# Moving an attention ahead of a transposed mixing matrix in a software pipeline of four graph layers

## The chip, the cores and the metric

One core of one Trainium2 chip. The metric is the device time of one execution in microseconds (us), lower is better; of several runs the median counts.

## The reference, cut to what matters

The input `x` is 32 samples of 256 nodes by 512 features. Each sample goes through four residual layers on its own; all share one 256x256 matrix `adj`.

```python
h = relu(layernorm(x)); x = x + attention(h, wq0, wk0, adj, bm0)      # layer 0
h = relu(layernorm(x)); x = x + mixing(h, adj, W_lang, W_grav, W_V, W_O)  # layer 1
h = relu(layernorm(x)); x = x + (adj * adj).T @ h + bias              # layer 2
h = relu(layernorm(x)); x = x + attention(h, wq3, wk3, adj, bm3)      # layer 3

def attention(h, wq, wk, wm, bm):     # q, k: one number per feature column
    s = leaky_relu(q[None, :] + k[:, None])
    return relu(wm @ (h @ softmax(s).T) + bm)

def mixing(h, mask, ...):             # K is 256x256
    K = w * row_stochastic(relu(cosine(z_l)) * mask) + (1 - w) * row_stochastic(exp(-d2(z_g)) * mask)
    return K @ (h @ W_V.T) @ W_O.T    # z_l = h W_lang^T, z_g = h W_grav^T, off the diagonal
```

## The kernel before, in words

**Precision.** Every operand of a large matmul is kept as a rounded high part and a low part (`_hi`, `_lo`), and a product is three matmuls, high by high, high by low, low by high (`passes`, lines 360 to 364). ScalarE writes the high part by a copy out of the accumulators, VectorE the low part by a subtraction (`low`, line 844); for attention numerators GpSimd writes a share of the low parts (line 1217).

**Pipeline over samples.** Each engine has its own program: a function `body(b, k, turn)` with the engine's steps of one round, which `steps` (line 285) calls for b = -1 to 33, b = 4 to 29 as a loop of two rounds a turn. A round works on three samples at once: layer 0 and the start of layer 1 of sample b, the rest of layer 1 and the start of layer 2 of sample b-1, the end of layer 2 and layer 3 of sample b-2. The order of an engine's work is the order of the calls in its body, written out by hand; engines meet only by semaphores (`wait_ge`, `then_inc`), and an engine that waits holds up all that stands behind the wait.

**The part of a round that the change touches**, by engine (line of the call in the body):

- TensorE (596 to 646): `values(1, b-1)`, 12 matmuls, the second half of the value product; `turn_mixing(b-1)`, four transposes of the finished mixing matrix K, which wait for VectorE's `k_done`; `attend(1, b-2)`, the second attention (layer 3): 24 matmuls, which wait for the low parts of values and numerators (`pv_lo`, `e_lo_01`, `e_lo_23`), then two matmuls for the row sums, which wait for GpSimd's `e_sum_lo`; `mix`, 12 matmuls in all, K by values, which waits for `kt_lo`; `turn_h(b)`, eight transposes of the normalised features, which wait for `norm_done[1]`; then `z_of` twice (96 matmuls), the features by W_lang and W_grav. Three parts of `mix` stand ahead of `turn_h` and one behind it. In the last round with mixing, b = 32, all of `mix` stands ahead of `attend`.
- VectorE (1142 to 1162): `coefficients`, `value_low(0)`, `scale_gravity` and `mixing_sum` (two instructions each; the second gives `k_done`), `scale_out(0, b)` (first attention's output by the inverse sums), `value_low(1)`, `e_low(1, b-2)`, the residual addition of layer 0 (line 1155), the low part of the turned K (1158), `norm_stats(1)` and `normalise(1)`, between which GpSimd's `deviation(1)` makes the inverse deviation `rstd`.
- ScalarE (798 to 823): `value_high(1)`, `e_high_23(1)`, `biased_relu(0)`, the copy of the turned K (808), `sum_high(1)` (713), `inverse_sums(1)` (a logarithm and an exponential, 739 and 741), the high part of the turned features (821).
- GpSimd (1263 to 1296): `e_low(1)`, three additions of the row sums (1229, 1235, 1237), `sum_low(1)` (1242, waits for ScalarE's `sum_high(1)`), `deviation(1)` (1250, 1255). SP only loads the next sample and stores the finished one.

Of the kernel before, what the change touches and what calls it, by code (L numbers as in the profile page):

```python
# [32 lines left out]
def emit(nc, x, adj, wq0, wk0, bm0, w_lang, w_grav, w_v, w_o, gate, log_sigma, bias2, wq3, wk3, bm3, out):  # L33
# [15 lines left out]
    with ctx:  # L49
# [245 lines left out]
        def exists(e):  # L295

            return not isinstance(e, int) or 0 <= e < B
# [61 lines left out]
        def _(pe):  # L359
# [174 lines left out]
            def turn_mixing(e):  # L534

                pe.wait_ge(k_done, e + 1)
                for t in range(CT):
                    for n in range(CT):
                        last = nc.tensor.transpose(ps_kt[:, t, n * P:(n + 1) * P], mix_l[:, n, t * P:(t + 1) * P],  # L539
                                                   ident[:, :])  # L540
                last.then_inc(kt_done, 1)

            def mix(parts, e):

                pe.wait_ge(kt_lo, e + 1)
                pe.wait_ge(pv_lo[1], e + 1)
                for n, t in parts:
                    last = passes(ps_b[:, n, :], [v[:, t, n * P:(n + 1) * P] for v in k_t],
                                  [v[:, t, :] for v in pv], t == 0, t == CT - 1)
                if parts[-1] == (1, 1):  # L550
                    last.then_inc(kp_done, 1)
# [44 lines left out]
            def body(b, k, turn):  # L596
                if exists(b):
                    project(0, b)
                    spread_keys(0, b)
                    spread_query(0, b)  # L600
                if first(b):
                    turn_weight(1, w_in[0], 1, weight_load[0])
                    for half in range(2):
                        turn_weight(2 + half, w_in[1], half, weight_load[1])
                    weight_product(4, 0)
                    for half in range(2):
                        turn_weight(5 + half, w_in[2], half, weight_load[2])
                if exists(b - 1):
                    grams(b - 1)
                if exists(b - 2):  # L610
                    project(1, b - 2)
                    spread_keys(1, b - 2)
                    spread_query(1, b - 2)
                if exists(b - 1):
                    add_lengths(b - 1)
                    spread_norms(b - 1)
                    values(0, b - 1)
                if exists(b):
                    attend(0, b)
                if first(b):  # L620
                    weight_product(7, 1)
                if exists(b - 1):
                    values(1, b - 1)
                    turn_mixing(b - 1)

                if exists(b - 1) and not exists(b):
                    mix(((0, 0), (0, 1), (1, 0), (1, 1)), b - 1)
                if exists(b - 2):
                    attend(1, b - 2)
                if exists(b - 1) and exists(b):  # L630
                    mix(((0, 0), (0, 1), (1, 0)), b - 1)
                if exists(b):
                    turn_h(b)
                if exists(b - 1) and exists(b):
                    mix(((1, 1),), b - 1)
                if exists(b):
                    if first(b):
                        pe.wait_ge(setup_lo, 6)
                    if later(b - 1):
                        pe.wait_ge(o_scaled[1], b - 1)  # L640
                    elif later(b):
                        pe.wait_ge(pv_lo[1], b)
                    z_of(ps_zl, lang_t, b, zl_done)
                    z_of(ps_zg, grav_t, b, zg_done)
                if exists(b - 1):
                    fixed(b - 1)
# [7 lines left out]
        def _(act):  # L654
# [11 lines left out]
            def weight_high(n):  # L666
                act.wait_ge(setup_pe, n + 2)
                target = ((lang_t[0], w_o_t)[n // 2] if n < 4 else vo_t[0] if n in (4, 7) else grav_t[0])
                nc.scalar.copy(target[:, half_rows(n), :], ps_setup[n][:, :, :]).then_inc(setup_hi, 1)
# [91 lines left out]
            def body(b, k, turn):  # L761
                if first(b):
                    setup()
                    weight_high(0)
                if exists(b):
                    y_high(0, b)
                if first(b):
                    weight_high(1)
                    weight_high(2)
                if exists(b - 2):  # L770
                    h_high(3, b - 2)
                if exists(b):
                    exponentials(0, b)
                if first(b):
                    weight_high(3)
                if exists(b - 2):
                    y_high(1, b - 2)
                if exists(b):
                    e_high_01(0, b)
                if exists(b - 1):  # L780
                    gravity(b - 1)
                if exists(b):
                    e_high_23(0, b)
                if first(b):
                    weight_high(4)
                    weight_high(5)
                    weight_high(6)
                if exists(b - 2):
                    exponentials(1, b - 2)
                if exists(b):  # L790
                    sum_high(0, b)
                if exists(b - 2):
                    e_high_01(1, b - 2)
                if exists(b - 1):
                    value_high(0, b - 1)
                if exists(b):
                    inverse_sums(0, b)
                if exists(b - 1):
                    value_high(1, b - 1)
                if exists(b - 2):  # L800
                    e_high_23(1, b - 2)
                if exists(b):
                    biased_relu(0, b)
                if first(b):
                    weight_high(7)
                if exists(b - 1):
                    act.wait_ge(kt_done, b)
                    nc.scalar.copy(k_t[0], ps_kt).then_inc(kt_hi, 1)
                if exists(b - 2):
                    sum_high(1, b - 2)  # L810
                if exists(b - 1) and not exists(b):
                    h_high(2, b - 1)
                if exists(b - 2):
                    inverse_sums(1, b - 2)
                if exists(b):
                    if later(b):
                        act.wait_ge(pv_done[1], b)
                    for half in range(2):
                        rows = slice(2 * half, 2 * half + 2)
                        act.wait_ge(ht_done[half], b + 1)  # L820
                        nc.scalar.activation(h_t[0][:, rows, :], ps_ht[:, rows, :], ACT.Relu).then_inc(ht_hi[half], 1)  # L821
                if exists(b - 2):
                    biased_relu(1, b - 2)
                if exists(b - 1) and exists(b):
                    h_high(2, b - 1)
                if exists(b):
                    act.wait_ge(zl_done, b + 1)
                    if later(b):
                        act.wait_ge(kp_done, b)
                    nc.scalar.copy(z_l[0][:, :, :], ps_zl).then_inc(zl_hi, 1)  # L830
                if exists(b + 1):
                    h_high(0, b + 1)
                if exists(b):
                    act.wait_ge(zg_done, b + 1)
                    nc.scalar.copy(z_g[0][:, :, :], ps_zg).then_inc(zg_hi, 1)
# [7 lines left out]
        def _(dve):  # L843
# [237 lines left out]
            def body(b, k, turn):  # L1081
# [60 lines left out]
                if exists(b - 1):  # L1142
                    coefficients(b - 1)
                    value_low(0, b - 1)
                    scale_gravity(b - 1)
                    mixing_sum(b - 1)
                if exists(b):
                    scale_out(0, b)
                if exists(b - 1):
                    value_low(1, b - 1)  # L1150
                if exists(b - 2):
                    e_low(1, b - 2)
                if exists(b):
                    dve.wait_ge(o_relu[0], b + 1)
                    nc.vector.tensor_tensor(x_now, x_now, o_buf[:, 0, :, :], ALU.add).then_inc(x1_done, 1)
                if exists(b - 1):
                    dve.wait_ge(kt_hi, b)
                    low(k_t[1], ps_kt, k_t[0]).then_inc(kt_lo, 1)
                if exists(b):
                    dve.wait_ge(x1_done, b + 1)  # L1160
                    norm_stats(1, b, x_now)
                    normalise(1, b, x_now)
                if first(b):
                    weight_low(7)
                if exists(b - 2) and exists(b):
# [157 lines left out]
```

## Time and profile before

| | |
|---|---|
| Runs | 2046.33, 2046.67, 2047.23 us; median 2046.67 |
| Profiled execution | 2046.53 us, span 2044.7 us |
| TensorE busy | 1754.0 us (86%), 10324 matmuls |
| VectorE busy | 1614.3 us (79%) |
| ScalarE, GpSimd busy | 793.4 us (39%), 832.3 us (41%) |
| DMA | mean 19 GB/s |
| TensorE's mean granted clock | 0.938 of full speed |

The span runs from the first to the last instruction of the profiled execution; its own time is 1.8 us longer. In rows of the trace an engine's short name stands ahead of the line: PE is TensorE, DVE VectorE, ACT ScalarE, POOL GpSimd. A row of a timeline gives start, length, engine, line of the kernel, operation, written tile <- read tiles, shape, count, and in brackets the idle time before it and what ended it. Lines 362 to 364 and 846 are helpers, so the tiles tell which step it is: z_l_lo is also the tile of the low value part, z_g that of the turned K. The granted clock is a share of full speed, where 1.00 is 2.4 GHz and 0.50 is 1.2 GHz.

### The profile page before, as it was taken

The numbers are of one execution on the slowest core, as the hardware profiler recorded it, in microseconds if no ns is written. First come the engines' busy times: TensorE is split into PE (matmuls) and PEld (weight loads), VectorE is DVE, ScalarE is ACT, GpSimd is POOL, SyncE is SP. The second block draws the span as 40 slices with busy tenths as digits, with TensorE's granted clock in tenths as the row PEclk, the third lists the DMA queues.
The fourth block names the chain that finished last, engine by engine and source line by source line (L and its number), as shares of the span: only waits on it lengthen the run. The fifth ranks groups of instructions, "written<-read, shape, count | busy, mean of one in ns | idle before, by whom it ended". The sixth has DMA issues, their size and how long they took to land.

```text
span 2044.7 us, 28561 instructions
## 1 busy us (share of the span) xinstructions
PE 1754.0 (86%) x10324; PEld 1524.8 (75%) x10324; DVE 1614.3 (79%) x2780; ACT 793.4 (39%) x1389; POOL 832.3 (41%) x710
## 2 busy tenths in 40 slices
PE   6798888888888898888898888898888898888885
PEld 4677777777777777777787777787777787777773
DVE  5588888887888887888887888877888877888863
ACT  3333344443344443344443344443334443434432
POOL 1233444443444443444443444443444443443433
PEclk9999999999999999999999999999999999999997
DMA  3000000000000000000000000000000000000000
GB/s 103 11 11 21 22 21 12 10 21 21 21 21 10 11 21 21 21 21 6 14 21 21 21 21 2 19 21 21 21 21 0 21 21 21 21 21 1 21 11 21
DMA packets 21939, 38.74 MB, mean 19 GB/s; under 512 B 3089, under 2 KB 3345, under 8 KB 21905
## 3 DMA queue, kind: packets, MB, share of 16 engines
q1 hardware_dynamic: 21904, 38.29, 5.3%
q8 instruction: 21, 0.34, 0.1%
q14 instruction: 14, 0.11, 0.0%
HBM read 21.50 MB, written 16.78 MB: 19 GB/s over the span
## 4 chain that ended last, share of the span: by engine, by line
issue 49%; POOL 29%; DVE 14%; PE 5%; ACT 2%; POOLq 1%; DMA 0%; SPq 0%; DVEq 0%; ACTq 0%
POOL e_sum L1237 5%; POOL e_sum_lo L1242 4%; POOL e_sum L1235 4%; POOL o_buf L1261 4%; POOL rstd L1255 3%; POOL var_eps L1250 2%; POOL x_b L1293 2%; DVE norm L928 2%; POOL e_sum L1229 2%; DVE y_lo L846 2%; DVE q_rel L961 2%; POOL lengths L1270 2%; DVE e_full L974 1%; DVE diag_l L1015 1%; DVE stats L897 1%
## 5 line engine op out<-in xcount | busy, mean ns | idle before, releaser
L1250 POOL TENSOR_TENSOR var_eps<-mean_var,eps_col 128x2 f32<-128x2 f32 x128 | 51.8, 405 | 381.5 <-DVE mean_var L904 378.3
L928 DVE TENSOR_SCALAR norm<-x_a,mean_var,rstd 128x512 f32<-128x512 f32 x128 | 121.9, 993 | 61.8 <-POOL rstd L1255 61.8
L1261 POOL TENSOR_TENSOR o_buf<-o_buf,x_b 128x1024 f32<-128x1024 f32 x32 | 76.5, 2390 | 217.0 <-ACT o_buf L746 217.0
L974 DVE TENSOR_SCALAR e_full<-w_row,exp_s,exp_q 128x512 f32<-128x512 f32 x256 | 161.0, 653 | 3.9 <-ACT w_row L695 3.3
L1220 POOL TENSOR_TENSOR e_lo<-e_full,e_hi 128x512 fp32r<-128x512 f32 (+1 forms) x64 | 117.7, 1839 | 109.8 <-ACT e_hi L704 109.8
L1242 POOL TENSOR_TENSOR e_sum_lo<-e_sum,e_sum_hi 128x512 fp32r<-128x512 f32 x64 | 93.2, 1456 | 148.9 <-ACT e_sum_hi L713 148.9
L539 PE MATMUL ps<-ident,mix_l 128*128 128x128 f32 x128 | 34.7, 424 | 137.6 <-DVE mix_l L1067 137.6
L759 ACT ACTIVATE h_b_hi<-norm 128x1024 fp32r<-128x1024 f32 x64 | 67.9, 1061 | 216.7 <-DVE norm L928 216.7
L362 PE MATMUL ps_a<-e_hi,y_hi 128*128 128x512 f32 x256 | 134.3, 524 | 6.9 <-POOL e_lo L1220 6.9
L539 PEld LDWEIGHTS ps<-ident,mix_l 128*128 128x128 f32 x128 | 22.3, 211 | 151.1 <-DVE mix_l L1067 151.0
L746 ACT ACTIVATE o_buf<-o_buf,bm_col 128x512 f32<-128x512 f32 x128 | 85.4, 718 | 121.9 <-DVE o_buf L1078 121.9
L846 DVE TENSOR_TENSOR e_lo<-e_full,e_hi 128x1024 fp32r<-128x1024 f32 (+1 forms) x96 | 118.3, 1233 | 17.2 <-ACT e_hi L708 17.2
L1270 POOL TENSOR_TENSOR lengths<-lengths,mhalf_col 128x2 f32<-128x2 f32 x32 | 31.3, 979 | 241.8 <-DVE lengths L1009 241.8
L586 PE MATMUL ps_a<-h_t_hi,lang_t_hi 128*128 128x256 f32 x512 | 128.2, 283 | 0.3 <-ACT h_t_hi L821 0.3
L363 PE MATMUL ps_a<-e_lo,y_hi 128*128 128x512 f32 x256 | 128.2, 501 | 0.0
L586 PE MATMUL ps_a<-h_t_hi,lang_t_lo 128*128 128x256 f32 x512 | 128.2, 283 | 0.0
L586 PE MATMUL ps_c<-h_t_hi,grav_t_hi 128*128 128x256 f32 x512 | 127.3, 282 | 0.0
L586 PE MATMUL ps_c<-h_t_hi,grav_t_lo 128*128 128x256 f32 x512 | 127.3, 282 | 0.0
L362 PE MATMUL ps_a<-vo_t_hi,h_t_hi 128*128 128x512 f32 x256 | 105.3, 411 | 22.3 <-DVE y_lo L846 22.3
L364 PE MATMUL ps_a<-e_hi,y_lo 128*128 128x512 f32 x256 | 123.2, 481 | 0.0
L1235 POOL TENSOR_TENSOR e_sum<-e_sum,e_full 128x512 f32<-128x512 f32 x64 | 91.8, 1435 | 72.5 <-DVE e_full L974 69.6
L928 DVE TENSOR_SCALAR norm<-x_b,mean_var,rstd 128x512 f32<-128x512 f32 x128 | 64.2, 544 | 69.7 <-POOL rstd L1255 69.7
(212 smaller groups left out, 6167.3 us busy)
## 6 DMA issues: line engine op xcount, KB each, us to landing
x_a<-in_x SPq DMA_DIRECT2D x32, 512.0 KB, 3.5
out<-o_buf SPq DMA_DIRECT2D x32, 512.0 KB, 3.3
x_b<-in_L_gnn_W_lang SPq DMA_DIRECT2D x1, 1024.0 KB, 6.2
e_full<-in_L_gnn_W_O SPq DMA_DIRECT2D x1, 1024.0 KB, 9.0
o_buf<-in_L_gnn_W_grav SPq DMA_DIRECT2D x1, 1024.0 KB, 11.3
x_a<-in_L_gnn_W_V SPq DMA_DIRECT2D x2, 256.0 KB, 9.6
w_row<-in_adj SPq DMA_DIRECT2D x1, 256.0 KB, 3.6
bias_row<-in_L_gnn_bias SPq DMA_DIRECT2D x1, 256.0 KB, 6.8
```

The costliest lines, as they stand in the source:

```text
L362: nc.tensor.matmul(out, left[0], right[0], start=start, stop=False, skip_group_check=True)
L363: nc.tensor.matmul(out, left[0], right[1], start=False, stop=False, skip_group_check=True)
L364: return nc.tensor.matmul(out, left[1], right[0], start=False, stop=stop, skip_group_check=True)
L586: nc.tensor.matmul(target[:, o, :], part[:, t, :], h_t[0][:, t, :], start=(o % 2 == 0 and t == 0 and part is parts[0]), stop=False, skip_g ...
L846: return nc.vector.tensor_tensor(out_lo, full, hi.bitcast(F32), ALU.subtract)
L928: last = nc.vector.tensor_scalar(norm[:, t, :], x_in[:, t, :], mean_var[:, layer, t, 0:1], rstd[:, layer, t:t + 1], ALU.subtract, ALU.mult)
L974: done = nc.vector.tensor_scalar(e_full[:, n, :], w_row[:, a, :], exp_s[:, a, n:n + 1], exp_q[:, a, n:n + 1], ALU.mult, ALU.max)
L1220: nc.gpsimd.tensor_tensor(e_hl[a][1][:, 0:a + 1, :], e_full[:, 0:a + 1, :], e_hl[a][0][:, 0:a + 1, :].bitcast(F32), ALU.subtract).then_inc ...
L1235: nc.gpsimd.tensor_tensor(total, total, e_full[:, 2, :], ALU.add).then_inc(e_part_sum[a], 1)
L1237: nc.gpsimd.tensor_tensor(total, total, e_full[:, 3, :], ALU.add).then_inc(e_summed[a], 1)
L1242: nc.gpsimd.tensor_tensor(e_sum_hl[1][:, :], e_sum[:, :], e_sum_hl[0][:, :].bitcast(F32), ALU.subtract).then_inc(e_sum_lo[a], 1)
L1261: nc.gpsimd.tensor_tensor(o_buf[:, 1, :, :], o_buf[:, 1, :, :], x_b[:, k, :, :], ALU.add).then_inc(x4_done, 1)
```

## The change

On TensorE `attend(1, b-2)` moves ahead of `turn_mixing(b-1)`, `turn_h(b)` stands between `turn_mixing` and `mix`, and the four parts of `mix` stand together behind it, in all rounds. ScalarE makes `sum_high(1)` and `inverse_sums(1)` ahead of the copy of the turned K. VectorE makes `scale_gravity` behind `e_low(1)`, `mixing_sum` between `norm_stats(1)` and `normalise(1)`, and the low part of the turned K behind `normalise(1)`. GpSimd's and SP's programs stay as they are.

```diff
--- before.py
+++ after.py
@@ -621,18 +621,14 @@
                     weight_product(7, 1)
                 if exists(b - 1):
                     values(1, b - 1)
+                if exists(b - 2):
+                    attend(1, b - 2)
+                if exists(b - 1):
                     turn_mixing(b - 1)
-
-                if exists(b - 1) and not exists(b):
+                if exists(b):
+                    turn_h(b)
+                if exists(b - 1):
                     mix(((0, 0), (0, 1), (1, 0), (1, 1)), b - 1)
-                if exists(b - 2):
-                    attend(1, b - 2)
-                if exists(b - 1) and exists(b):
-                    mix(((0, 0), (0, 1), (1, 0)), b - 1)
-                if exists(b):
-                    turn_h(b)
-                if exists(b - 1) and exists(b):
-                    mix(((1, 1),), b - 1)
                 if exists(b):
                     if first(b):
                         pe.wait_ge(setup_lo, 6)
@@ -803,15 +799,14 @@
                     biased_relu(0, b)
                 if first(b):
                     weight_high(7)
+                if exists(b - 2):
+                    sum_high(1, b - 2)
+                    inverse_sums(1, b - 2)
                 if exists(b - 1):
                     act.wait_ge(kt_done, b)
                     nc.scalar.copy(k_t[0], ps_kt).then_inc(kt_hi, 1)
-                if exists(b - 2):
-                    sum_high(1, b - 2)
                 if exists(b - 1) and not exists(b):
                     h_high(2, b - 1)
-                if exists(b - 2):
-                    inverse_sums(1, b - 2)
                 if exists(b):
                     if later(b):
                         act.wait_ge(pv_done[1], b)
@@ -1142,24 +1137,26 @@
                 if exists(b - 1):
                     coefficients(b - 1)
                     value_low(0, b - 1)
+                if exists(b):
+                    scale_out(0, b)
+                if exists(b - 1):
+                    value_low(1, b - 1)
+                if exists(b - 2):
+                    e_low(1, b - 2)
+                if exists(b - 1):
                     scale_gravity(b - 1)
-                    mixing_sum(b - 1)
-                if exists(b):
-                    scale_out(0, b)
-                if exists(b - 1):
-                    value_low(1, b - 1)
-                if exists(b - 2):
-                    e_low(1, b - 2)
                 if exists(b):
                     dve.wait_ge(o_relu[0], b + 1)
                     nc.vector.tensor_tensor(x_now, x_now, o_buf[:, 0, :, :], ALU.add).then_inc(x1_done, 1)
+                    dve.wait_ge(x1_done, b + 1)
+                    norm_stats(1, b, x_now)
+                if exists(b - 1):
+                    mixing_sum(b - 1)
+                if exists(b):
+                    normalise(1, b, x_now)
                 if exists(b - 1):
                     dve.wait_ge(kt_hi, b)
                     low(k_t[1], ps_kt, k_t[0]).then_inc(kt_lo, 1)
-                if exists(b):
-                    dve.wait_ge(x1_done, b + 1)
-                    norm_stats(1, b, x_now)
-                    normalise(1, b, x_now)
                 if first(b):
                     weight_low(7)
                 if exists(b - 2) and exists(b):
```

## Rows read from the trace of the kernel before

**Rows 1.** Waits of TensorE; columns: us in total, times, longest us

```profile
PE ps L539 <- DVE mix_l L1067: 137.6, 31, 6.0
```

**Rows 2.** TensorE in order of time; start us, us, line, operands, idle before

```profile
1010.59 0.40 PE L364 MATMUL ps_a<-vo_t_hi,h_t_lo 128*128 128x512 f32 x1
1015.37 1.11 PE L539 MATMUL ps<-ident,mix_l 128*128 128x128 f32 x4 [4.38 <-DVE mix_l L1067]
...
1021.19 0.40 PE L362 MATMUL ps_a<-e_hi,y_hi 128*128 128x512 f32 x1
...
1024.21 0.40 PE L486 MATMUL ps<-e_sum_lo,ones_r 128*128 128x512 f32 x1
...
1026.51 1.03 PE L558 MATMUL ps_c<-ident,norm 128*128 128x128 f32 x8
...
1028.08 0.28 PE L586 MATMUL ps_a<-h_t_hi,lang_t_hi 128*128 128x256 f32 x1
...
1044.20 0.39 PE L426 MATMUL ps_c<-wy_hi,h_a_hi 128*128 128x258 f32 x1 [0.78 <-DVE z_g_lo L846]
...
1936.83 1.12 PE L539 MATMUL ps<-ident,mix_l 128*128 128x128 f32 x4 [4.44 <-DVE mix_l L1067]
...
2006.60 1.45 PE L574 MATMUL ps_b<-h_b_lo,w_hi 128*128 128x512 f32 x4 [1.79 <-DVE h_b_lo L935]
```

**Rows 3.** Windows: us, busy by engine, PEclk (granted clock), DMA

```profile
1015.40:1020.90 5.50, 5.50 (x15) 4.51 (x16) 5.50 (x7) 2.33 (x4) 1.57 (x1) 0.50 0.00 0
1056.50:1060.50 4.00, 2.30 (x12) 1.61 (x12) 3.49 (x8) 3.02 (x6) 2.29 (x2) 1.00 0.00 0
...
2007.40:2008.00 0.60, 0.60 (x2) 0.00 (x0) 0.00 (x0) 0.00 (x0) 0.60 (x1) 0.50 0.00 0
```

**Rows 4.** VectorE in order of time, first full round and the round read

```profile
93.49 0.60 DVE L1061 TENSOR_SCALAR mix_g<-mix_g,per_row 128x256 f32<-128x256 f32 x2
94.13 0.88 DVE L1067 SCALAR_TENSOR_TENSOR mix_l<-mix_l,per_row,mix_g 128x256 f32<-128x256 f32 x2
...
1009.65 2.79 DVE L1061 TENSOR_SCALAR mix_g<-mix_g,per_row 128x256 f32<-128x256 f32 x2
1012.48 2.83 DVE L1067 SCALAR_TENSOR_TENSOR mix_l<-mix_l,per_row,mix_g 128x256 f32<-128x256 f32 x2
1015.23 1.21 DVE L1078 TENSOR_TENSOR o_buf<-ps_c,rec 128x1024 f32<-128x1024 f32 x1
...
1016.97 1.21 DVE L846 TENSOR_TENSOR e_lo<-e_full,e_hi 128x1024 fp32r<-128x1024 f32 x1
1018.10 1.21 DVE L1155 TENSOR_TENSOR x_a<-x_a,o_buf 128x1024 f32<-128x1024 f32 x1
1019.23 0.68 DVE L846 TENSOR_TENSOR z_g_lo<-ps,z_g_hi 128x512 fp32r<-128x512 f32 x1
1019.84 1.27 DVE L897 BATCH_NORM_STATS2 stats<-x_a 128x6 f32<-128x512 f32 x2
1021.29 0.25 DVE L904 BATCH_NORM_AGGREGATE mean_var<-stats 128x2 f32<-128x6 f32 x2 [0.19 <-DVE stats L897]
1022.63 1.00 DVE L928 TENSOR_SCALAR norm<-x_a,mean_var,rstd 128x512 f32<-128x512 f32 x2 [1.09 <-POOL rstd L1255]
```

**Rows 5.** GpSimd in order of time, the same round

```profile
1008.60 2.41 POOL L1220 TENSOR_TENSOR e_lo<-e_full,e_hi 128x1024 fp32r<-128x1024 f32 x1 [1.98 <-ACT e_hi L704]
...
1012.37 1.26 POOL L1235 TENSOR_TENSOR e_sum<-e_sum,e_full 128x512 f32<-128x512 f32 x1
1013.71 1.32 POOL L1237 TENSOR_TENSOR e_sum<-e_sum,e_full 128x512 f32<-128x512 f32 x1
1018.88 1.57 POOL L1242 TENSOR_TENSOR e_sum_lo<-e_sum,e_sum_hi 128x512 fp32r<-128x512 f32 x1 [3.85 <-ACT e_sum_hi L713]
```

**Rows 6.** ScalarE in order of time, the same round

```profile
1009.54 0.63 ACT L741 ACTIVATE rec<-rec 128x512 f32<-128x512 f32 x1
...
1011.51 1.05 ACT L708 CAST e_hi<-e_full 128x1024 fp32r<-128x1024 f32 x1
```

More of the change, by code:

```diff
@@ L623, in body @@
                     values(1, b - 1)
-                    turn_mixing(b - 1)
-                if exists(b - 1) and not exists(b):
-                    mix(((0, 0), (0, 1), (1, 0), (1, 1)), b - 1)
                 if exists(b - 2):
                     attend(1, b - 2)
-                if exists(b - 1) and exists(b):
-                    mix(((0, 0), (0, 1), (1, 0)), b - 1)
+                if exists(b - 1):
+                    turn_mixing(b - 1)
                 if exists(b):
                     turn_h(b)
-                if exists(b - 1) and exists(b):
-                    mix(((1, 1),), b - 1)
+                if exists(b - 1):
+                    mix(((0, 0), (0, 1), (1, 0), (1, 1)), b - 1)
                 if exists(b):
@@ L1144, in body @@
                     value_low(0, b - 1)
-                    scale_gravity(b - 1)
-                    mixing_sum(b - 1)
                 if exists(b):
@@ L1152, in body @@
                     e_low(1, b - 2)
+                if exists(b - 1):
+                    scale_gravity(b - 1)
                 if exists(b):
```

## The prediction

> **What bounds the kernel now.** I read the waits first, then the order of one round on each engine. One round is one turn of the loop over samples; the transposes of the mixing matrix start at 1015.37 and, 15 rounds later, at 1936.83 [rows 2], so a round takes 921.46 / 15 = 61.43 us. TensorE is the engine that others wait for, and its largest wait by far is the one of `turn_mixing` for VectorE's `mixing_sum`: 137.6 us in 31 waits [rows 1], 4.4 us a round. All times below are of the round of b around 1010 us.
>
> In that round [rows 2] the last matmul of `values(1)` starts at 1010.59, then TensorE stands for 4.38 us until 1015.37. After it the clock is at its lower level (1.2 GHz): 0.50 over 1015.4 to 1020.9, all of it busy [rows 3], which loses 5.5 / 2 = 2.75 us. So the wait costs about 4.4 + 2.7 us a round. `z_of` starts at 1028.08. A second stall, 0.78 us at 1044.20, is for the low part of z_g.
>
> Why is the mixing sum late? `scale_gravity` takes 2.79 us and `mixing_sum` 2.83 us for two instructions each, where the same pairs took 0.60 and 0.88 us in the first full round at 93.5 us [rows 4]. In that time GpSimd works almost without a gap from 1008.60 to 1015.03 [rows 5]. VectorE's pair at 1012.48 ends at 1015.31, 0.28 us after GpSimd's at 1015.03; the other way round GpSimd's `sum_low` of 1018.88 ends at 1020.45, 1.14 us after VectorE's addition of 1018.10 ends [rows 4, 5]. So on operands that both read from SBUF the two take turns, one instruction each.
>
> **The change, step by step.** No arithmetic, transfer or wait condition is added or removed; no DMA is issued by a moved step, and SP's and GpSimd's queues keep their order. Three orders change, and the working follows them through one round.
>
> *Attention first.* Its first operand, GpSimd's low part, is ready at 1008.60 + 2.41 = 1011.0 [rows 5], so it starts behind `values(1)` at 1011.1. At the full clock a matmul follows the last after (1024.21 - 1021.19) / 13 = 0.232 us [rows 2]. It also needs the low value parts. `scale_out(0)` now starts when the inverse sums end, 1009.54 + 0.63 = 1010.2 [rows 6], takes 1.21 us [rows 4], and the second value part (0.68, as the low part of k_t [rows 4]) follows ScalarE's copy, done about 1011.6 (the products end at 1011.0, and such a copy takes some 0.6): ready at 1012.4. The first 12 matmuls run to 1013.9 with no wait there. The next 12 need VectorE's low part of the numerators. ScalarE's high part ends at 1011.51 + 1.05 = 1012.6 [rows 6]; GpSimd is then in its second addition until 1013.63 [rows 5], so VectorE ends about 1.1 us later (its 1.21 less what it does before the turn), at 1014.7. New stall: 0.85 us; then 12 matmuls to 1017.6.
>
> *Row sums.* GpSimd's last addition gets its turn at 1014.7 and ends at 1015.85; ScalarE's copy (0.63, as the exponential in [rows 6], since it stands ahead of the copy of k_t now) makes 1016.5, and GpSimd asks for `sum_low` at 1016.6. VectorE, which waited out that addition with `scale_gravity`, is through with the pair at about 1016.3 and holds the turn with the residual addition until 1017.5. `sum_low` ends 1.14 later, 1018.6. TensorE waits 1.0 us, and its two sums end by 1019.2, results at 1019.4.
>
> *Mixing sum and normalising.* The statistics take 1.70 us from their start to the end of the aggregation (1019.84 to 1021.54 [rows 4]): 1017.4 to 1019.1. `mixing_sum` now fills VectorE's wait for GpSimd's rstd (1.09 us [rows 4]), 0.88 us: k_t can be turned from 1020.0, a stall of 0.8 us. GpSimd's two small steps share turns with the pair. That cost isn't in the trace; below is 0, above 0.88 if all of the pair comes first. I take 0.2, since they alternate: normalising (1.00 [rows 4]) is from 1020.4 to 1021.4.
>
> *Features, then mixing in one piece.* The turn of the mixing matrix is over at 1020.5; `turn_h` waits to 1021.5 (1.0 us) and takes 0.8 us until the next matmul can start (1.03 with the last one's end [rows 2]). ScalarE has two passes of 0.63 [rows 6] behind the sums, then the copy of k_t: 1021.3. VectorE's low part of k_t comes behind normalising, 1022.1. So when TensorE gets to the mixing at 1022.3 its operands are there; 12 matmuls, 2.8 us, `z_of` at 1025.1. Queued behind that low part are `scale_out(1)` and the low parts of h_t; by 1.21 and 1.3 us they end at 1024.6, before `z_of` asks for them.
>
> *Sum.* 1028.08 - 1025.1 = 3.0 us a round. The stalls remain 0.85 + 1.0 + 0.8 + 1.0 = 3.65 us of 4.38: what is gained is mainly the clock, since no piece is long. The addition of the mixed values, which VectorE did late behind its own queue, now follows the mixing at once; the chain from there to the low part of z_g moves by 3.8 us, and of the stall of 0.78 us I count 0.7 as gone: 3.7 us.
>
> *The clock.* Whether it holds in the new stretch (1.2 us of work between 1017.8 and 1021.5) no row shows. From 1056.5 to 1060.5 TensorE was busy 2.30 of 4.00 us, with stalls, at 1.00; but after the stall of 1.79 us at 2006.60, in the tail, it was at 0.50 by 2007.4 [rows 2, 3]. Cost between 0 and 2.75 us a round; I take 0.3, a fall in one round of nine, for each new stall is nearer to the first row. That leaves 3.4 us a round.
>
> By the Trainium skill's "TensorE: Matmul & The Clock Gate", section "A second HAM failure mode: psum-queue depth-cycling", frequent small idles between groups of matmuls make the clock swing between its levels, and the price is paid between the bursts. It speaks against this change: by it the sum would be that of the first rival, by the row at 1056.5 it would be the forecast's. The trace has a row for each.
>
> *The ends.* 30 rounds (b = 2 to 31) have all parts. In round 1 no attention stands ahead, and the mixing sum moves behind addition and statistics: 0 to 4.4 us lost (the wait of a round), I take 2. In the last, 24 matmuls (5.6 us) go ahead of the final mixing, into a wait of 6.0 us, the longest of [rows 1]: 0 to 5.6 lost, I take 1.
>
> 30 x 3.4 - 3 = 99 us. The profiled execution took 2046.53 us (span 2044.7), the median of the runs is 2046.67, so they stand alike: 2046.5 - 99 = 1947.5 us.
>
> **Rivals.**
> 1. *The clock falls in every round.* The stall is spread, not removed, and the moved transposes are little work. For it: the tail's row; against: the one at 1056.5. If mixing and features alone run slow, 1.4 us a round is lost: 30 x 2.3 - 3 = 66, 1980 us; at the old 2.75, 30 x 0.95 - 3 = 25, 2021 us.
> 2. *GpSimd's `sum_low` takes its turn ahead of the residual addition.* That decides within 0.3 us (1016.3 against 1016.6): if `scale_gravity` ends that much later, the addition ends at 1019.0, k_t and features come 1.5 us later, TensorE stands almost 3 us at a stretch and the clock falls. `turn_h` then starts at 1022.9 and with the mixing takes 1.9 + 5.1 us, `z_of` at 1029.9. That is 1.8 us late, of which 0.75 comes back at z_g: 30 x 1.05 + 3 = 35 slower, 2081 us. Against it: the pair's 0.60 us when free, which is what I used.
> 3. *VectorE holds the low part of z_g back*, so the 0.7 us stay: 30 x 2.7 - 3 = 78, 1968.5 us. VectorE is without a pause there, but its chain starts earlier.
>
> **Numbers.** Forecast 0.58, rivals 0.22, 0.10, 0.10. Range 1925 to 2010: the low end is 4.1 us a round (clock always up, small steps of GpSimd not delayed), the high end is most of rival 1. Left out are rival 2 and the worst of rival 1. About 0.2% (4 us) is what a measurement of this kernel can tell from no change. Faster: the forecast, rival 3 and 0.18 of rival 1, 0.86; slower 0.11, same 0.03.
>
> **What would show it.** Right: attention starts within 0.3 us of `values(1)`; four stalls of about 1 us; `sum_low` behind the residual addition; the clock at 1.00 from 1015 to 1028 in most rounds; a round of about 58 us. Wrong: a clock of 0.50 over features and mixing in each round (rival 1); a stall of over 2 us ahead of `turn_mixing` (rival 2); the stall at z_g unchanged (rival 3). A wait for the row sums of over 2 us would break the working at its second step.

## The result and the profile after

The changed kernel takes 1962.71 us (median; 1961.14 to 1966.20), the kernel before 2046.50 beside it: a ratio of 0.9596, 95% interval 0.9578 to 0.9614. The profiled execution took 1966.20 us (span 1964.4, mean granted clock 0.983). The forecast was 1947.5 us, its range 1925 to 2010.

Lines of the changed kernel are numbered 3 to 5 lower on VectorE and GpSimd than before. TensorE's line on the page, and its waits after the change (in total, times, longest):

```profile
PE 1719.3 (88%) x10324; PEld 1468.9 (75%) x10324; DVE 1555.3 (79%) x2780; ACT 796.9 (41%) x1389; POOL 879.1 (45%) x710
```

```profile
PE ps_c L558 <- DVE norm L923: 30.8, 32, 2.2
...
PE ps L539 <- DVE mix_l L1062: 25.3, 31, 5.7
PE ps L485 <- POOL e_sum_lo L1239: 24.0, 31, 1.2
...
PE ps_a L362 <- DVE e_lo L841: 19.3, 30, 0.7
PE ps_c L426 <- DVE z_g_lo L841: 12.3, 29, 1.4
```

The wait of 137.6 us for `mixing_sum` [rows 1] is now four waits of 19 to 31 us, 99.4 us together. Of the 80.3 us by which the span is shorter, 45.6 are TensorE's standing (span less busy: 290.7 before, 245.1 after); the other 34.7 are busy time (1754.0 to 1719.3) of the same 10324 matmuls. That split makes the clock look smaller than it is. A row shows a matmul for 0.40 us where the next one starts 0.23 us after it, and idle time counts from the shown end. So each of the three stalls that a round has more than before moves some 0.17 us from standing to busy, about 15 us over 30 rounds (an estimate from these rows): some 30 us of standing and 50 of busy time gained. What the clock alone is worth, run 1 below tells.

The same stretch on TensorE, in order of time:

```profile
163.19 0.66 PE L539 MATMUL ps<-ident,mix_l 128*128 128x128 f32 x4 [0.65 <-DVE mix_l L1062]
...
973.60 0.40 PE L364 MATMUL ps_a<-vo_t_hi,h_t_lo 128*128 128x512 f32 x1
...
977.77 0.50 PE L362 MATMUL ps_a<-e_hi,y_hi 128*128 128x512 f32 x1 [0.62 <-DVE e_lo L841]
...
981.60 0.50 PE L485 MATMUL ps<-e_sum_hi,ones_r 128*128 128x512 f32 x1 [0.76 <-POOL e_sum_lo L1239]
...
982.99 0.66 PE L539 MATMUL ps<-ident,mix_l 128*128 128x128 f32 x4 [0.66 <-DVE mix_l L1062]
984.58 1.09 PE L558 MATMUL ps_c<-ident,norm 128*128 128x128 f32 x8 [0.94 <-DVE norm L923]
...
988.28 0.29 PE L586 MATMUL ps_a<-h_t_hi,lang_t_hi 128*128 128x256 f32 x1
...
1004.34 0.38 PE L426 MATMUL ps_c<-wy_hi,h_a_hi 128*128 128x258 f32 x1 [0.62 <-DVE z_g_lo L841]
...
1860.28 0.66 PE L539 MATMUL ps<-ident,mix_l 128*128 128x128 f32 x4 [0.66 <-DVE mix_l L1062]
```

The first and the last row shown of line 539 are 29 rounds apart: 1697.09 / 29 = 58.52 us a round. Before, the same 29 rounds ran from the row below to the one at 1936.83 [rows 2], 1780.01 us, 61.38 each:

```profile
156.82 0.66 PE L539 MATMUL ps<-ident,mix_l 128*128 128x128 f32 x4 [4.44 <-DVE mix_l L1067]
```

In the round read stand four stalls of 0.62 to 0.94 us where one of 4.38 stood [rows 2]. From the last matmul of `values(1)` to `z_of` it is 988.28 - 973.60 = 14.68 us, for 17.49 before.

The transposes of line 539 take 0.66 us for 1.11 before, because the clock is up now. Two windows, the stretch with the stalls in this round and a stretch in the round around 400 us (busy time of TensorE matmuls, its weight loads, VectorE, ScalarE, GpSimd, then the granted clock):

```profile
977.70:984.60 6.90, 4.48 (x19) 2.92 (x19) 6.08 (x13) 2.44 (x4) 4.28 (x4) 1.00 0.00 0
399.80:402.20 2.40, 2.40 (x10) 2.11 (x9) 2.13 (x3) 1.74 (x4) 0.00 (x0) 0.50 0.00 0
```

1.00 in the first (2.4 GHz), where 0.50 stood behind the old stall [rows 3]. The second is one of four rounds of 30 in which the clock still fell (1.2 GHz), with the same stalls before it. Those took 59.6 to 59.9 us, an undisturbed round 58.27. A fifth, from 337.76 on, took 59.7 us at the full clock: its load of the next sample landed after 5.37 us, where 3.9 is usual, and VectorE stood for it:

```profile
350.01 1.29 DVE L892 BATCH_NORM_STATS2 stats<-x_a 128x6 f32<-128x512 f32 x2 [1.61 <-DMA x_a<-in_x]
```

Both engines behind the stalls, VectorE first, then GpSimd, in the round read:

```profile
975.60 2.12 DVE L841 TENSOR_TENSOR e_lo<-e_full,e_hi 128x1024 fp32r<-128x1024 f32 x1 [0.26 <-ACT e_hi L704]
977.64 1.64 DVE L1056 TENSOR_SCALAR mix_g<-mix_g,per_row 128x256 f32<-128x256 f32 x2
979.20 1.21 DVE L1150 TENSOR_TENSOR x_a<-x_a,o_buf 128x1024 f32<-128x1024 f32 x1
...
982.08 0.85 DVE L1062 SCALAR_TENSOR_TENSOR mix_l<-mix_l,per_row,mix_g 128x256 f32<-128x256 f32 x2
983.52 1.00 DVE L923 TENSOR_SCALAR norm<-x_a,mean_var,rstd 128x512 f32<-128x512 f32 x2 [0.59 <-POOL rstd L1252]
...
994.17 1.29 DVE L892 BATCH_NORM_STATS2 stats<-x_a 128x6 f32<-128x512 f32 x2 [0.62 <-DMA x_a<-in_x]
```

```profile
976.71 2.15 POOL L1234 TENSOR_TENSOR e_sum<-e_sum,e_full 128x512 f32<-128x512 f32 x1
979.59 1.96 POOL L1239 TENSOR_TENSOR e_sum_lo<-e_sum,e_sum_hi 128x512 fp32r<-128x512 f32 x1 [0.73 <-ACT e_sum_hi L709]
982.24 0.34 POOL L1247 TENSOR_TENSOR var_eps<-mean_var,eps_col 128x2 f32<-128x2 f32 x1 [0.70 <-DVE mean_var L899]
982.66 0.82 POOL L1252 TENSOR_TENSOR rstd<-var_eps,mhalf_col 128x2 f32<-128x2 f32 x1
```

`mixing_sum` takes 0.85 us for 2.83 before [rows 4]: it now runs beside nothing of GpSimd but two steps on 128x2. VectorE's last row shown is new: the statistics wait for the load of the next sample. The DMA issues of SP in the two kernels, before and then after (start, length):

```profile
1030.43 0.38 SPq L349 DMA_DIRECT2D x_a<-in_x  x1
1032.15 0.39 SPq L352 DMA_DIRECT2D out<-o_buf  x1
```

```profile
989.88 0.38 SPq L349 DMA_DIRECT2D x_a<-in_x  x1
990.52 0.39 SPq L352 DMA_DIRECT2D out<-o_buf  x1
```

The load and the store of 512 KB each now start 0.64 us apart, for 1.72 before.

### The profile page after: what moved, and what is told of

Its sections match the earlier page's. It is cut to its first block, busy times and chain, and to the rows that moved or that the text cites. A ratio compares the mean times of both kernels' runs of the same rounds, so it can differ in the third digit from the quotient of the medians.

```text
span 1964.4 us, 28530 instructions
## 1 busy us (share of the span) xinstructions
PE 1719.3 (88%) x10324; PEld 1468.9 (75%) x10324; DVE 1555.3 (79%) x2780; ACT 796.9 (41%) x1389; POOL 879.1 (45%) x710
## 4 chain that ended last, share of the span: by engine, by line
issue 47%; POOL 34%; DVE 13%; PE 3%; ACT 1%; POOLq 1%; DMA 0%; SPq 0%; DVEq 0%
POOL e_sum L1234 7%; POOL e_sum_lo L1239 5%; POOL e_sum L1232 5%; POOL rstd L1252 4%; POOL o_buf L1258 4%; POOL var_eps L1247 3%; POOL x_b L1290 2%; DVE norm L923 2%; POOL e_sum L1226 2%; DVE y_lo L841 2%; POOL lengths L1267 2%; DVE q_rel L956 2%; DVE e_full L969 1%; DVE diag_l L1010 1%; DVE stats L892 1%
## 5 line engine op out<-in xcount | busy, mean ns | idle before, releaser
L1247 POOL TENSOR_TENSOR var_eps<-mean_var,eps_col 128x2 f32<-128x2 f32 x128 | 56.2, 439 | 431.6 <-DVE mean_var L899 431.6
L841 DVE TENSOR_TENSOR e_lo<-e_full,e_hi 128x1024 fp32r<-128x1024 f32 (+1 forms) x96 | 147.5, 1537 | 25.0 <-ACT e_hi L704 25.0
L1234 POOL TENSOR_TENSOR e_sum<-e_sum,e_full 128x512 f32<-128x512 f32 x64 | 135.9, 2123 | 5.0
L362 PE MATMUL ps_a<-e_hi,y_hi 128*128 128x512 f32 x256 | 107.9, 422 | 31.7 <-DVE e_lo L841 19.3
L1239 POOL TENSOR_TENSOR e_sum_lo<-e_sum,e_sum_hi 128x512 fp32r<-128x512 f32 x64 | 104.7, 1636 | 53.2 <-ACT e_sum_hi L709 53.2
L1232 POOL TENSOR_TENSOR e_sum<-e_sum,e_full 128x512 f32<-128x512 f32 x64 | 93.7, 1465 | 72.5 <-DVE e_full L969 69.6
L674 ACT COPY qk_col<-ps_a 128x4 f32<-128x4 f32 x64 | 10.4, 162 | 267.4 <-PE ps_c L431 267.4
L841 DVE TENSOR_TENSOR z_l_lo<-ps_a,z_l_hi 128x512 fp32r<-128x512 f32 (+1 forms) x96 | 83.0, 864 | 26.2 <-ACT z_l_hi L696 22.7
L363 PE MATMUL ps_a<-e_lo,y_hi 128*128 128x512 f32 x256 | 102.2, 399 | 0.0
L364 PE MATMUL ps_a<-e_hi,y_lo 128*128 128x512 f32 x256 | 102.2, 399 | 0.0
## 6 DMA issues: line engine op xcount, KB each, us to landing
o_buf<-in_L_gnn_W_grav SPq DMA_DIRECT2D x1, 1024.0 KB, 11.3
```

The lines of the kernel that those rows point to most:

```text
L362: nc.tensor.matmul(out, left[0], right[0], start=start, stop=False, skip_group_check=True)
L363: nc.tensor.matmul(out, left[0], right[1], start=False, stop=False, skip_group_check=True)
L841: return nc.vector.tensor_tensor(out_lo, full, hi.bitcast(F32), ALU.subtract)
L1232: nc.gpsimd.tensor_tensor(total, total, e_full[:, 2, :], ALU.add).then_inc(e_part_sum[a], 1)
L1234: nc.gpsimd.tensor_tensor(total, total, e_full[:, 3, :], ALU.add).then_inc(e_summed[a], 1)
L1239: nc.gpsimd.tensor_tensor(e_sum_hl[1][:, :], e_sum[:, :], e_sum_hl[0][:, :].bitcast(F32), ALU.subtract).then_inc(e_sum_lo[a], 1)
```

## The experiments

Ratios are to the kernel before, timed beside each run. Two theories stood at the start. **Clock theory**: the long stall cost twice, as idle time and as a slow clock behind it, and the change gains by breaking it up, which needs VectorE's new order. **Rival**: the gain comes from less waiting alone. Later runs ask where the missing 0.5 us a round went.

**1. The clock alone.** The kernel before with 17 matmuls on data at hand, whose results nobody reads, in the stall ahead of `turn_mixing`:

```diff
+            def fill(e):
+                pe.wait_ge(adj_scale, e + 1)
+                for _ in range(17):
+                    nc.tensor.matmul(ps_7[:, :], ones_r[:, :], lang_t[0][:, 0, :], start=True, stop=True)
...
+                if exists(b - 1) and exists(b - 2):
+                    fill(b - 1)
+                if exists(b - 1):
                     turn_mixing(b - 1)
```

> The kernel before, with 17 extra matmuls (128x512, into the bank that the turned matrix will overwrite, result unused) between the second value product and the transposes of the mixing matrix, in the rounds that have a second attention; they take 17 x 0.232 = 3.9 us of the 4.4 us that TensorE stands there. Theory (most of the gain of the change is the clock, not the standing itself): the granted clock stays at 1.00 through the attention, 2.5 us a round come back, about 1970 us, though TensorE does more work. Rival (the gain is the standing that the change shortened): 2040 to 2052 us.

Measured: 1972.86 us, ratio 0.9642 (0.9628 to 0.9657). The added matmuls and the transposes behind them, and the window of [rows 3] in this kernel:

```profile
977.65 4.13 PE L538 MATMUL ps<-lang_t_hi,ones_r 128*128 128x512 f32 x17
...
982.28 0.66 PE L545 MATMUL ps<-ident,mix_l 128*128 128x128 f32 x4 [0.51 <-DVE mix_l L1076]
```

```profile
982.30:988.80 6.50, 6.50 (x30) 5.28 (x31) 5.97 (x9) 2.33 (x4) 1.78 (x2) 1.00 0.00 0
```

No order changed and `mixing_sum` is as late as before, but the clock stays at 1.00 and 72.7 us are gone (2045.53 to 1972.86), 2.42 a round (58.96 for 61.38). The stall at z_g stays:

```profile
PE ps_c L426 <- DVE z_g_lo L855: 24.8, 31, 1.4
```

The clock theory holds: most of what the change gains can be had without moving anything, and the rival's 2040 to 2052 us did not come.

**2. The change without VectorE's part.** VectorE's program as before, TensorE's and ScalarE's as after; the edit is the last hunk group of the change, undone.

> The changed kernel with VectorE's order of before; TensorE and ScalarE as changed. Theory (the attention can only go first because VectorE makes its operands first): the attention stops after 6 matmuls for the second value part until about 1017.0 on the time scale of the prediction's round, the low part of k_t stands ahead of the statistics and holds up the features to about 1030, the clock falls twice; 7 to 10 us a round, 2180 to 2270 us. Rival (TensorE's order carries the gain, VectorE's order is a detail): within 30 us of the changed kernel's 1963.

Measured: 2273.40 us, ratio 1.1106 (1.1084 to 1.1128), 3 us above the expected upper end. TensorE's two largest waits:

```profile
PE ps_c L558 <- DVE norm L923: 184.0, 32, 7.0
PE ps_a L362 <- DVE z_l_lo L841: 137.6, 31, 4.5
```

The second adds up to the old wait's 137.6 us by chance; it is another one, for the low value part, which now stands behind `mixing_sum` on VectorE while attention needs it. For the normalised features TensorE waits another 5.8 us a round (184.0 / 32). Without VectorE's order the new order of TensorE loses 11%.

**3. Rival 2 of the prediction, brought about.** `mixing_sum` directly behind `scale_gravity`:

```diff
                     scale_gravity(b - 1)
+                    mixing_sum(b - 1)
...
                     norm_stats(1, b, x_now)
-                if exists(b - 1):
-                    mixing_sum(b - 1)
-                if exists(b):
                     normalise(1, b, x_now)
```

> The changed kernel with the mixing sum directly behind the scaling of the gravity part, ahead of the residual addition, instead of in VectorE's wait for rstd. Theory (GpSimd's low part of the row sums gets its turn between the two instructions and the addition comes behind it): the residual addition 1.7 us later, features 1.4 us later, TensorE stands about 3.9 us ahead of them and the clock falls in most rounds; 1.5 to 4.5 us a round, 2008 to 2100 us. Rival (VectorE has the same work either way, and the turned matrix is ready sooner): 1957 to 1969 us.

Measured: 2055.56 us, ratio 1.0051 (1.0036 to 1.0066): half a per cent slower than before. One round, first GpSimd, then VectorE, then TensorE, with the clock behind it:

```profile
1023.58 1.35 POOL L1237 TENSOR_TENSOR e_sum_lo<-e_sum,e_sum_hi 128x512 fp32r<-128x512 f32 x1 [0.73 <-ACT e_sum_hi L709]
...
1023.30 1.92 DVE L1062 SCALAR_TENSOR_TENSOR mix_l<-mix_l,per_row,mix_g 128x256 f32<-128x256 f32 x2
1025.14 1.22 DVE L1151 TENSOR_TENSOR x_a<-x_a,o_buf 128x1024 f32<-128x1024 f32 x1
...
1030.25 1.97 PE L558 MATMUL ps_c<-ident,norm 128*128 128x128 f32 x8 [4.10 <-DVE norm L923]
...
1029.90:1033.30 3.40, 3.05 (x12) 2.77 (x13) 3.13 (x5) 1.64 (x3) 0.00 (x0) 0.50 0.00 0
```

GpSimd's step comes between the two halves of `mixing_sum`, the residual addition waits behind them, and everything after it is late: TensorE stands 4.10 us in a piece and its clock falls. Rival 2 was right in kind, and less dear than worked out (2081); one call moved by three lines is worth 93 us.

By the Trainium skill, "SBUF — State Buffer", section "Who interferes with whom", a VectorE instruction with two SBUF inputs contends with a GpSimd instruction that reads SBUF, and issue order decides which of them blocks. These rows agree, with 1.92 us for a pair that takes 0.88 when GpSimd is still [rows 4].

**4. The store kept away from the load.** The store waits for VectorE's low part of the third features (`h_lo[2]`) in place of the sample's last addition:

```diff
                 if exists(b - 2):
-                    sp.wait_ge(x4_done, b - 1)
+                    if exists(b):
+                        sp.wait_ge(h_lo[2], b)
+                    else:
+                        sp.wait_ge(x4_done, b - 1)
                     sp.dma_start(out_view[b - 2], o_buf[:, 1, :, :]).then_inc(stored, 16)
```

> The changed kernel with the store of a finished sample issued behind the low part of layer 2's features (about 7 us later), so that it no longer runs beside the load of the next sample. Theory (the stall for the low part of z_g stayed because the load now shares its time with the store, and VectorE waits for it): the load lands in about 3.4 us, VectorE's waits for it (14.1 us in 29) go, TensorE's for the low part of z_g fall from 12.3 us to under 4; about 1953 us. Rival (the load's own length decides, since VectorE reaches it sooner): the waits stay, 1960 to 1966 us.

Measured: 1961.12 us, ratio 0.9599 (0.9584 to 0.9614): no gain. The waits did go. DMA issues (KB each, median us from issue to landing), VectorE's wait for the load and TensorE's for the low part of z_g; first of the change:

```profile
x_a<-in_x SPq DMA_DIRECT2D x32, 512.0 KB, 3.9
out<-o_buf SPq DMA_DIRECT2D x32, 512.0 KB, 4.7
...
DVE stats L892 <- DMA x_a<-in_x: 14.1, 29, 2.9
```

and of this run:

```profile
x_a<-in_x SPq DMA_DIRECT2D x32, 512.0 KB, 3.5
out<-o_buf SPq DMA_DIRECT2D x32, 512.0 KB, 2.8
...
DVE stats L895 <- DMA x_a<-in_x: 3.2, 2, 2.8
...
PE ps_c L429 <- DVE z_g_lo L844: 1.8, 2, 1.4
```

So the stall at z_g was the load, delayed by the store: an undisturbed round is 57.85 us, for 58.27. But the clock now falls in seven stretches of the loop, one of them here:

```profile
455.29 1.97 PE L561 MATMUL ps_c<-ident,norm 128*128 128x128 f32 x8 [0.94 <-DVE norm L926]
```

The seven rounds around these falls take 59.2 to 60.8 us, 14.5 us more in all. The shorter rounds had brought 30 x 0.42 = 12.6 us, and the four falls of the change cost some 6, so the falls took back a good part of it in this profile; runs 6 and 7 below take them away. The mechanism at z_g was shown; the expected time was missed because I held the number of falls constant.

**5. The mixing in two pieces**, three parts ahead of `turn_h` as in the kernel before, the rest as in the change:

```diff
                     turn_mixing(b - 1)
+                if exists(b - 1):
+                    mix(((0, 0), (0, 1), (1, 0)), b - 1)
                 if exists(b):
                     turn_h(b)
                 if exists(b - 1):
-                    mix(((0, 0), (0, 1), (1, 0), (1, 1)), b - 1)
+                    mix(((1, 1),), b - 1)
```

> The changed kernel with the mixing product cut as before: three parts ahead of the turn of the features, one behind it. Theory (the low part of k_t comes behind normalising on VectorE, so the features are ready first): TensorE waits about 1.5 us at a stretch for it, then the features come 2.1 us later and z_of 0.4 us; with some more falls of the clock 0.4 to 1.2 us a round, 1972 to 2000 us. Rival (the cut costs nothing, the order of the attention is all): 1957 to 1969 us.

Measured: 2019.85 us, ratio 0.9877 (0.9862 to 0.9892), 20 us above the range. Two waits of TensorE:

```profile
PE ps_b L362 <- DVE z_g_lo L843: 49.6, 32, 2.1
...
PE ps_c L426 <- DVE z_g_lo L843: 22.3, 31, 1.4
```

The first, for the low part of the turned K, is new; the second is back near its 24.8 us of run 1. An undisturbed round takes 59.1 to 59.4 us, about 1 more than the change. The clock falls in 20 of 30 rounds, far more than the "some more falls" that were expected. The new stall is 1.6 us on average (49.6 / 32), the one it stands in for 0.94; that its length brings the falls is argued from this, and no run shows it.

**6. The change with matmuls in its stalls**, two ahead of `turn_mixing` and three ahead of `turn_h`, results unread; and **7.** the same in the kernel of run 4:

```diff
+            def fill(n):
+                for _ in range(n):
+                    nc.tensor.matmul(ps_b[:, 0, :], ones_r[:, :], lang_t[0][:, 0, :], start=True, stop=True)
...
+                    if exists(b - 2):
+                        pe.wait_ge(mixed_g, b)
+                        fill(2)
                     turn_mixing(b - 1)
+                if exists(b - 2) and exists(b):
+                    fill(3)
```

> The changed kernel with five extra matmuls (128x512, result overwritten by the mixing product) a round in the stalls that are left: two ahead of the transposes of the mixing matrix, three ahead of those of the features. Theory (rounds of 59.7 us among rounds of 58.3 are those in which the clock fell): no fall in the loop, four times 1.4 us saved, about 1957 us. Rival (the extra matmuls delay the transposes as much as they save): 1963 us or more.

> The kernel with the late store (store_late) and the five extra matmuls of after_fill. Theory (the late store gives 0.4 us a round, which falls of the clock took back: 7 stretches at 0.50 inside the loop): without falls each round is 57.9 us, 30 x (58.5 - 57.9) = 18 us below the changed kernel, about 1945 us. Rival (what took the gain back was something else than the clock): 1956 to 1963 us.

Measured: 1956.55 us, ratio 0.9566 (0.9553 to 0.9579), and 1942.33 us, ratio 0.9498 (0.9485 to 0.9511). No fall of the clock in the loop in either: rounds of 58.27 and 57.83 us on average, the undisturbed lengths of runs without these matmuls, and none from the second on longer than 58.43 and 58.03. The two costs are apart now: falls are worth 6.2 us in the change and 18.8 in run 4, the store's distance is worth 14.2 us once the clock is held.

**8. The residual addition and statistics ahead of `scale_gravity`**, on top of run 7:

```diff
-                if exists(b - 1):
-                    scale_gravity(b - 1)
                 if exists(b):
                     dve.wait_ge(o_relu[0], b + 1)
...
                     norm_stats(1, b, x_now)
                 if exists(b - 1):
+                    scale_gravity(b - 1)
                     mixing_sum(b - 1)
```

> store_fill with VectorE's residual addition and statistics ahead of the scaling of the gravity part, so that scaling and mixing sum both stand in the wait for rstd. Theory: the addition follows GpSimd's last addition at once, 0.5 us earlier, the features 0.45 us earlier, 30 x 0.4 = 12 us, about 1933 us. Rival (the two pairs, 1.5 us, outlast the wait of 1.1 us and GpSimd's small steps wait for their turn): as store_fill or up to 15 us slower.

Measured: 1937.38 us, ratio 0.9473 (0.9460 to 0.9486): 5 us of the 12 that were expected (1945 to 1933). Two waits of TensorE, first in run 7, then here:

```profile
PE ps L547 <- DVE mix_l L1075: 11.3, 31, 5.7
PE ps L488 <- POOL e_sum_lo L1252: 24.0, 31, 1.1
```

```profile
PE ps L547 <- DVE mix_l L1075: 31.2, 31, 6.3
...
PE ps L488 <- POOL e_sum_lo L1251: 10.5, 31, 1.2
```

The wait for the row sums fell from 24.0 us to 10.5, but that for `mixing_sum` rose from 11.3 to 31.2: what was freed for the one is late for the other. Rounds are 0.14 us shorter, some 4 us in all. Round 1 took 57.6 us for 59.2, but the stretch from the last residual addition to the end 106.9 for 105.0.

**9. The last round in its old order**, on top of run 8: for b = 32 alone, TensorE's transposes and mixing ahead of attention, ScalarE's copy of k_t ahead of the row sums, VectorE's two gravity steps behind `value_low(0)`. **10.** is run 8 again, beside it.

```diff
+                if exists(b - 1) and not exists(b):
+                    turn_mixing(b - 1)
+                    mix(((0, 0), (0, 1), (1, 0), (1, 1)), b - 1)
                 if exists(b - 2):
                     attend(1, b - 2)
```

> add_first with the order of before in the last round that has a mixing (b = 32) alone, on TensorE, VectorE and ScalarE. Theory (ahead of the last mixing the 24 matmuls of the attention are no cover but a delay: from the last residual addition of the loop to the end the changed kernel takes 2.8 us more than the one before): 2 to 3 us below add_first, about 1935 us. Rival (that part is spread over the waits behind it): as add_first.

> add_first once more, on the chip of old_tail: 1937 us by either theory.

Measured: 1936.53 us (1935.17 to 1939.84), ratio 0.9466 (0.9452 to 0.9479), and 1938.78 us (1937.85 to 1940.51), ratio 0.9477 (0.9464 to 0.9490). The ranges overlap: what the last round's order is worth isn't settled. Run 8's kernel, measured twice, beats both kernels of the change: 5.2 to 5.3% below the one before, some 25 us below the changed one.

## Why the prediction was right, and where not

The change's round shown above starts 36.99 us earlier than the one of the working (973.60 for 1010.59). Put on its scale:

| step | forecast | measured |
|---|---|---|
| low part of the numerators ends | 1014.7 | 1014.71 |
| `sum_low` ends, row sums start | 1018.6 | 1018.54, 1018.59 |
| `turn_mixing` | 1020.0 | 1019.98 |
| `turn_h` | 1021.5 | 1021.57 |
| `z_of` | 1025.1 | 1025.27 |

- **Attention, row sums, normalising: right**, by the turns of VectorE and GpSimd read from [rows 4, 5]. `sum_low` ended 1.14 us behind the residual addition, the difference taken from the kernel before.
- **Rival 2 stayed away**, though its mechanism is real (run 3). Its other condition, VectorE ready 0.3 us ahead of GpSimd, held: the addition starts at 979.20, `sum_low` asks at 979.59.
- **The clock: right in kind.** I took one round in nine at 2.75 us (0.3 a round); it was 4 of 30 at some 1.5 us (0.2). How often it falls was a guess that came out: run 5, with one stall of 1.6 us, had 20 of 30. Rival 1 did not come. "TensorE: Matmul & The Clock Gate" of the Trainium skill, section "A second HAM failure mode: psum-queue depth-cycling", has frequent small idles make the clock swing. That happened in 4 of 30 rounds of the change and in 20 of 30 of run 5, so the trace agrees in part: the swing is there, but not in every round.
- **What failed: "of the stall of 0.78 us I count 0.7 as gone".** A mean of 0.39 us stayed ((12.3 - 1.4) / 28), so 0.39 went. Behind it stands the sentence that "no DMA is issued by a moved step, and SP's and GpSimd's queues keep their order". Order was kept, distance was not: on the scale of the round before, the load's issue moved forward by 3.56 us (1030.43 to 1026.87) and the store's by 4.64 (1032.15 to 1027.51). Run 4 shows it: with the store late, both waits are gone. Half of rival 3's price came, for another reason; its own, VectorE without a pause, is not what the rows show, for VectorE stands 0.62 us for the load.
- **The sum.** `z_of` gained 2.81 us of 3.0. With the stall at z_g (0.39 of 0.7) and the falls (0.2 of 0.3) that makes 3.0; 2.86 came (61.38 less 58.52) for 3.4. 30 x 0.54 = 16.2 us, and the tail below, are the profiled execution's miss of 18.7; the median missed by 15.2.
- **The ends.** Round 1 lost about 1.75 us, forecast 2: the next residual addition is at 159.40, for 159.56 before, though it stands 1.9 us earlier in its round. From the last residual addition to the end it took 107.91 us for 105.13, though the rest of that round should have brought 2.9 - 1.9 = 1.0: 3.8 lost, forecast 1. In runs 6 and 7 the same stretch took 105.5 and 105.0 us; the granted clock over it is 0.82 before, 0.83 in the change's profile and 0.87 in those two. So they differ from the change by the clock too, and what the order costs there isn't settled.
- **Left open:** why the clock falls in these rounds and not in others with the same stalls. The falls come six, seven and seven rounds apart; no row that was read tells these rounds apart, and no run was aimed at it.

## What to carry to other kernels

A long stall of TensorE costs its length and again what the lower clock takes from the work behind it; ask first whether the stall can be broken up, or filled with matmuls that nobody reads, before moving anything. When VectorE and GpSimd work on the same memory, follow their turns instruction by instruction: here one call's place decided between 4% faster and 0.5% slower. And where two queues of steps move against each other, look at the distance between transfers, not only at their order.

## What the runs showed that I had not expected

- Matmuls with unread results gain 72.7 us by themselves, almost as much as the reordering (83.8).
- Two transfers of 512 KB on SP's queue, issued 0.64 us apart, land after 3.9 and 4.7 us; with the store kept away they take 3.5 and 2.8.
- The first matmul of 128x512 behind a stall is shown at 0.50 us, the others at 0.40, at the full clock.
- Shortening a round can bring the clock down: run 4 took away a stall, and the falls went from four to seven stretches.
